# Second attention: full-array maximum products, halves of K and Q copied by DMA

**Profiler page.** The page is one execution under the profiler, slowest core; times in us unless marked ns, Lnnn a source line. Parts: engine busy times, 40 slices in busy tenths (PEclk is TensorE's granted clock), DMA queues, the critical chain, the costliest instruction groups (busy, mean ns, idle before and its releaser), DMA issues.

```text
span 393.2 us, 6450 instructions; the slowest of 8 cores (384.6 to 393.2 us)
## 1 busy us (share of the span) xinstructions
PE 368.7 (94%) x2455; PEld 265.1 (67%) x2455; DVE 262.3 (67%) x537; ACT 209.3 (53%) x391; POOL 161.7 (41%) x130
## 2 busy tenths in 40 slices
PE   6899999999999989999869999898999999997994
PEld 2465555555557778878768898766676666775994
DVE  3547656866742569869799989755367777734455
ACT  3346464545443037454249999177357777732321
POOL 1106745785567234235441221340434555652201
PEclk9689999999999999999989999998599999999899
DMA  7885000000000050000162100000000000000000
GB/s 194 233 249 185 0 2 2 0 2 1 2 0 2 15 200 2 2 0 2 40 153 74 40 18 0 2 0 1 0 2 2 0 2 0 2 2 0 2 0 15
DMA packets 11798, 14.23 MB, mean 36 GB/s; under 512 B 6443, under 2 KB 9464, under 8 KB 11256
## 3 DMA queue, kind: packets, MB, share of 16 engines
q1 hardware_dynamic: 11768, 13.83, 12.3%
HBM read 12.64 MB, written 1.18 MB: 35 GB/s over the span
## 4 chain that ended last, share of the span: by engine, by line
PE 78%; DVE 12%; DMA 3%; ACT 3%; issue 1%; POOL 1%; SPq 1%; DVEq 0%; ACTq 0%
PE ps L482 74%; DVE res L1589 2%; PE ps L894 2%; DMA arena<-wvA_dram 1%; PE ps L587 1%; DVE stats L1321 1%; DMA arena_r<-k_scratch 1%; DVE x L1335 1%; DVE minus_max L1406 1%; DVE mv L1324 1%; PE ps L503 1%; ACT arena_r L1100 1%; DMA k_scratch<-arena 1%; ACT arena L1142 1%; DVE res L1723 1%
## 5 line engine op out<-in xcount | busy, mean ns | idle before, releaser
L482 PE MATMUL ps<-arena_r 64*128 64x512 f32 (+3 forms) x608 | 119.7, 387 | 8.0 <-DMA arena_r<-k_scratch 3.1
L482 PEld LDWEIGHTS ps<-arena_r 64*128 64x128 f32 (+2 forms) x608 | 71.9, 190 | 44.7 <-issue 24.7
L1142 ACT ACTIVATE arena<-ps 128x1024 f32<-128x1024 f32 (+1 forms) x56 | 53.9, 962 | 57.9 <-PE ps L482 53.9
L354 POOL TENSOR_TENSOR arena<-arena 128x1024 f32<-128x1024 f32 x23 | 54.8, 2382 | 31.7 <-ACT arena L1142 30.3
L482 PE MATMUL ps<-wD_h,wqB_h 128*128 128x384 f32 x245 | 58.4, 348 | 0.0
L482 PE MATMUL ps<-arena 128*64 128x512 f32 (+2 forms) x288 | 55.3, 502 | 0.0
L1406 DVE TENSOR_REDUCE minus_max<-ps 128x1 f32<-128x512 f32 x64 | 41.1, 684 | 18.9 <-PE ps L482 18.5
L482 PEld LDWEIGHTS ps<-wD_h,wqB_h 128*128 128x128 f32 x245 | 44.8, 194 | 3.2 <-issue 0.2
L1279 ACT ACTIVATE arena<-ps,negm 128x512 f32<-128x512 f32 x64 | 43.0, 719 | 3.7 <-DVE negm L1665 3.7
L1665 DVE TENSOR_REDUCE negm<-ps 128x1 f32<-128x512 f32 x64 | 39.9, 680 | 3.1 <-PE ps L482 2.9
L482 PE MATMUL ps<-keyh,att_w 128*128 128x256 f32 (+2 forms) x128 | 39.3, 372 | 0.2
(11 more groups left out here) (212 smaller groups left out, 602.1 us busy)
## 6 DMA issues: line engine op xcount, KB each, us to landing
gate_up<-gate_up_dram SPq DMA_DIRECT2D x1, 2304.0 KB, 12.8
downF<-downF_dram SPq DMA_DIRECT2D x1, 1152.0 KB, 15.1
arena_r<-q_scratch SPq DMA_DIRECT2D x4, 256.0 KB
arena_r<-k_scratch SPq DMA_DIRECT2D x8, 128.0 KB
arena<-wvA_dram SPq DMA_DIRECT2D x2, 256.0 KB, 5.8
arena<-w1C_dram SPq DMA_DIRECT2D x1, 512.0 KB, 7.3
att_wo<-woA_dram SPq DMA_DIRECT2D x1, 512.0 KB, 6.6
w2C<-w2C_dram SPq DMA_DIRECT2D x1, 512.0 KB, 5.9
```

Of the source, the lines that this page charges most:

```text
L354: nc.gpsimd.tensor_tensor(acc[p % 2], first, pt[(TT * p + k) % SLOTS], ALU.add).then_inc(s["padd"], 1)
L482: return pe.matmul(out, lhsT, rhs, start=start, stop=stop, skip_group_check=True)
L1142: nc.scalar.activation(pt[i % SLOTS][0:n, 0:2 * width].rearrange("p (hh t) -> p hh t", hh=2), ps[0:n, 0:2, 0:width], ACT.Exp).then_inc(s[" ...
```

**Timings so far.**

- median of 3 runs: 392.92 us (391.35 to 394.27)
- profiled execution, its time: 395.46 us
- span of its slowest core (core 5): 393.2 us
- spans of the 8 cores: 384.6 to 393.2 us
- mean granted TensorE clock, by core: 0.960 to 0.986
- PE busy: 368.7 us (94%)
- DVE / ACT / POOL busy: 262.3 / 209.3 / 161.7 us
- the chain that ended last: PE 78%, DVE 12%, DMA 3%, ACT 3%
- DMA share in stage E: 0.00 to 0.01

**Reference program.**

```
xn = layernorm(x); ln = layernorm(latents)
q = ln @ Wq
k, v = split(concat([xn, ln]) @ Wkv, 2)
logits = einsum('bhld,bhsd->bhls', q * scale, k * scale)
w = softmax(logits)                      # over 589 keys
out = einsum('bhls,bhsd->bhld', w, v) -> (B, L, 1024) @ Wo
```

**Patch.** In stage E alone:

- The tiles of the maximum take both halves of the partitions: K1 (hi twice) against Q1 (hi and lo). The 589 keys are covered by two products of 296 columns (three are computed twice) in place of 512 and 78. Tiles go head by head.
- ACT no longer duplicates K1's half (`k_dup`) and Q2's half (`q_dup`), nor does DVE for the first pair. SyncE issues four DMAs per pair for it, within SBUF, one for each head of K1 and Q2. A tile waits for its head's K1 half and for Q's lo part, which DVE makes before K's.
- In the loop the first tile of pair p+1 comes behind the last weighted values and sums of pair p-1.
- Before the loop, pair 1's projections and ACT's copies of them stand amid the value products in place of behind them.

```diff
+MAX_W = 296
 # SyncE
+            for p in range(PAIRS):
+                for hh in range(2):
+                    sp.wait_ge(s["k_hi"], 2 * p + hh + 1)
+                    if p >= 1:
+                        sp.wait_ge(s[f"k_dup{hh}"], 16 * p)
+                    k1 = K1[p % 2][hh]
+                    sp.dma_start(k1[other_half[hh]].bitcast(F32), k1[own_half[hh]].bitcast(F32)).then_inc(s[f"k_dup{hh}"], 16)
+                sp.wait_ge(s["q_hi"], p + 1)
+                if p >= 1:
+                    sp.wait_ge(s["q_dup"], 32 * p)
+                for hh, r in enumerate(own_half):
+                    sp.dma_start(Q2[p % 2][hh][r].bitcast(F32), Q1[p % 2][hh][r].bitcast(F32)).then_inc(s["q_dup"], 16)
 # TensorE
                 def max_tile(p, i):
 
+                    hh, q = divmod(i, 2)
                     if i == 0:
-                        pe.wait_ge(s["k_hi"], p + 1)
                         pe.wait_ge(s["q_hi"], p + 1)
-                    q, hh = divmod(i, 2)
-                    r = own_half[hh]
-                    query = Q1[p % 2][hh][r, tok[q]]
+                        pe.wait_ge(s["q_lo"], p + 1)
+                    if q == 0:
+                        pe.wait_ge(s[f"k_dup{hh}"], 16 * (p + 1))
+                    query = Q1[p % 2][hh][:, tok[q]]
 ...
-                    mm(ps[:, 6, :], query, K1[p % 2][hh][r, 0:T])
-                    ins = mm(ps[:, 7, 0:CPAD], query, K1[p % 2][hh][r, T:T + CPAD])
+                    mm(ps[:, 6, 0:MAX_W], query, K1[p % 2][hh][:, 0:MAX_W])
+                    ins = mm(ps[:, 7, 0:MAX_W], query, K1[p % 2][hh][:, KEYS - MAX_W:KEYS])
 ...
-                    for g in range(3):
+                    for g in range(4):
                         value(g)
                     for i in range(n_max):
                         max_tile(0, i)
-                        for g in range(7 * i // n_max, 7 * (i + 1) // n_max):
-                            value(3 + g)
+                        if i < 2:
+                            value(4 + i)
+                        if i == 2:
+                            project_k(1)
+                            project_q(1)
+                    for g in range(6, 2 * nk):
+                        value(g)
                     max_rows(0)
-                    project_k(1)
-                    project_q(1)
 ...
                         score(p, 0)
-                        if ahead:
-                            max_tile(p + 1, 0)
                         if p >= 1:
                             weigh(p - 1, 2)
                             total(p - 1)
                         if p == last:
                             project_chunk(4)
+                        if ahead:
+                            max_tile(p + 1, 0)
                         score(p, 1)
 # ScalarE
                 for g in range(2 * nk):
 ...
-                    if stage == "E" and g == nk - 1:
-                        k_dup(0)
+                    if stage == "E" and g == 6:
+                        k_hi(1)
+                        q_hi(1)
 ...
-                if stage == "E":
-                    k_hi(1)
-                    q_hi(1)
 ...
-                        if ahead:
-                            k_dup(p + 1)
                         prob(p, 1)
-                        if ahead:
-                            q_dup(p + 1)
 # VectorE
-                    src = ps[:, 6:8, :].rearrange("p b c -> p (b c)")[:, 0:KEYS]
-                    v.tensor_reduce(minus_max[:, q, at:at + 1], src, AX, ALU.max, negate=True).then_inc(s["negmax"], 1)
+                    v.tensor_reduce(minus_max[:, q, at:at + 1], ps[:, 6:8, 0:MAX_W], mybir.AxisListType.XY, ALU.max, negate=True
+                                    ).then_inc(s["negmax"], 1)
 ...
-                    max_tile(0, 0)
+                    q_lo(0)
                     k_lo(0, 0)
-                    max_tile(0, 1)
                     k_lo(0, 1)
-                    max_tile(0, 2)
-                    q_lo(0)
-                    max_tile(0, 3)
-                    q_dup(0)
+                    for i in range(n_max):
+                        max_tile(0, i)
                     max_rows(0)
 ...
                         if ahead:
+                            q_lo(p + 1)
                             k_lo(p + 1, 0)
                             max_tile(p + 1, 0)
                             k_lo(p + 1, 1)
-                            q_lo(p + 1)
                             max_tile(p + 1, 1)
```

More of the change, by code:

```diff
@@ L224, in build @@
         PAIR = "v_mm v_act qk_mm k_hi q_hi k_lo q_lo max negmax mt score prob padd pv z sum recip over norm proj"
-        att = {"A": sems("A", PAIR + " mrow"), "E": sems("E", PAIR + " k_dup q_dup mrow0 mrow1 keys")}
+        att = {"A": sems("A", PAIR + " mrow"), "E": sems("E", PAIR + " k_dup0 k_dup1 q_dup mrow0 mrow1 keys")}
         B_ = sems("B", "pad fold kv ksplit kb v vzero vm q_mm q_hi q score sub prob tr pt pv sum over resid proj")
@@ L310, in _ @@
                     sp.dma_start(qk_parts[2 + u % 2][2 * DB * n:2 * DB * n + 2 * DB].bitcast(F32), src).then_inc(D_[f"qk{u}"], 16)
+            s, (K1, _, Q1, Q2) = att["E"], OPERANDS["E"]
+            for p in range(PAIRS):
[10 more added lines that the diff above has]
+                    sp.dma_start(Q2[p % 2][hh][r].bitcast(F32), Q1[p % 2][hh][r].bitcast(F32)).then_inc(s["q_dup"], 16)
             for t in range(OTT):
@@ L613, in score @@
                     if step == 0:
-                        pe.wait_ge(s["k_dup"], p + 1)
                         pe.wait_ge(s["k_lo"], p + 1)
@@ L627, in score @@
                         if step == 0 and j == 0:
-                            pe.wait_ge(s["q_dup"], p + 1)
+                            pe.wait_ge(s["q_dup"], 32 * (p + 1))
                         for hh in range(2):
@@ L1099, in k_hi @@
                     for hh, r in enumerate(own_half):
-                        ins = nc.scalar.copy(K1[p % 2][hh][r], k_bank[r])
-                    ins.then_inc(s["k_hi"], 1)
+                        nc.scalar.copy(K1[p % 2][hh][r], k_bank[r]).then_inc(s["k_hi"], 1)
                 def q_hi(p):
@@ L1110, in q_hi @@
                     ins.then_inc(s["q_hi"], 1)
[L1112 to L1121, removed]
                 def max_rows(p):
@@ L1386, in q_lo @@
                     ins.then_inc(s["q_lo"], 1)
[L1388 to L1391, removed]
                 def max_rows(p):
```

**Outcome.** The edit saved 1.5% of the run time.

The changed kernel took 387.3 us (median of 4 runs, 385.79 to 390.0) against 393.0 us before; the ratio is 0.985, with a 95% interval of 0.980 to 0.990. In a second comparison it took 387.5 us, ratio 0.985 (0.976 to 0.994). So it is 5.7 us faster. Medians from here on are of executions in which neither die ran slower than the other, and of the one profiled execution with a slower die (half-height products with the old start) only the four cores of the other die are read.

The account below looks back on a forecast made before the run. The prediction took PE to bound stage E. From 392.9 us it took 7 us for the tiles (7.5 less some 0.5 of new waits) and 3 us for the clock: 382.9, given as 383.0 us, range 377.5 to 390.

Parts of the forecast that it names:

- PE bounds the stage, so what its sequence sheds comes off the end: Stage E: PE is busy from end to end once the loop runs, so work it sheds shortens the total time.
- A tile (the two products of one maximum) gets 0.3 us shorter, 25 tiles count, 7.5 us: Stage E's maxima: a tile costs 0.57 us, 592 full-height columns 0.27 us; about 25 of 32 tiles gain, 7.5 us.
- Less some 0.5 us of new waits: Stage E: new waits take some 0.5 us off the 7.5 us gained on the tiles.
- The wait for ACT at the start moves and shrinks, and the low stretch goes with it, at slightly more than even odds: Stage E's start: PE's 1.27 us wait shrinks to perhaps 1 us elsewhere; low clock goes or shortens, 5 x 0.55, say 3 us.
- ACT's and VectorE's copies are off the path: Stage E: the copies that ACT and DVE no longer make are off the path; no gain was counted for them.
- The DMAs have room: Stage E: K's copies end 1.3 us behind 305.10, and the tile follows some 2 us later.

**Why the prediction was right in direction and about half in size.**

**Main cause.** The kernel became 5.7 us faster (ratio 0.985). Some 3.4 us of this is a shorter sequence of TensorE's own work in stage E, and the other 2.3 us is, by difference, less time at the low clock. The sequence is shorter because the products for the maxima now use all 128 partitions: with the height alone put back to 64, everything else as changed, the kernel took 392.0 us against 387.5 beside it, and stage E on cores with a clock of 1.00 throughout took 95.5 us against 91.2. The clock is better because either of two edits, the full height or the new start of the stage, keeps the long low stretch away; the table shows both. The last column is the mean over all cores and all executions, from first to last instruction.

| kernel | time, median | stage E, clock 1.00 throughout | stage E with one low stretch of 3.4 us | mean clock |
|---|---|---|---|---|
| before | 393.0 us | no such core | no such core | 0.975 |
| changed | 387.5 us | 91.1 to 91.2 us | no such core | 0.981 |
| height alone put back | 392.0 us | 95.5 to 95.6 us | no such core | 0.982 |
| old start alone put back | 387.4 us | no such core | 93.0 us | 0.983 |
| height and start put back | 397.1 us | no such core | 98.1 us | 0.972 |
| both, and the new waits taken out | 393.5 us | 94.5 us | 95.9 us | 0.976 |

**First, the loop.** A product of 64 partitions amid products of 128 makes the next weights load late: they began with their product after 0.18 us of idle time, where at one height they load 0.14 us ahead. A pair of heads took 10.15 us at half height and 9.53 us at full height, on every core, whether ACT had the copies or not. Over the loop that is 3.7 us (five periods 0.62 to 0.63 us shorter, one 0.55), and the tiles ahead of the loop and in its first pair give 0.7 us more.

**Second, the clock.** Before, TensorE worked at 1.2 GHz for 10 to 14 us after the first scores on seven of the eight cores. At full height no core of 24 in three profiled executions had such a long stretch, though in one of those kernels PE waited 2.34 us on a stretch where it had waited 1.27. At half height 12 of 28 had it: 7 of 8 before, 2 of 4 and 3 of 8 in the two kernels with the old start, and none of 8 with the new start. So it came only where half height and the old start met, with the new waits or without, and the means of the table say the same of the executions that were not profiled. A long stretch of about 10.5 us cost some 4.2 us of stage E, read from two groups of cores of one execution. What in the work the clock answers to is open.

**The terms of the forecast** (383.0 us, range 377.5 to 390):

- *PE bounds the stage, so what its sequence sheds comes off the end.* Right: the loop is PE busy from end to end in both kernels, and the pair period shrank with the products.
- *A tile (the two products of one maximum) gets 0.3 us shorter, 25 tiles count, 7.5 us.* This step missed in size: the height is worth 4.4 us of stage E, 0.63 us for each pair in the loop. It took two products of 296 columns at the pace of one of 512 (0.27 us). In the loop they took 0.38 us from start to start, so a tile gave 0.2 us (0.46 + 0.11 before, 0.38 after). Such a tile there loads its own weights only when it begins (both at 306.12 us); where they were loaded 0.23 us ahead, at 260.99 for a tile at 261.22 us, it took 0.28 us. Besides, the transposes behind the last tile came 0.1 us later in the loop (0.94 us from the third product behind the tile to the weighted values, 0.85 before), where PE reaches them before the last maximum is there.
- *Less some 0.5 us of new waits.* This missed by half: it was 1.0 us. Half-height products with the new waits and the new start took 95.5 us of stage E, and with neither 94.5, both at full clock. The term is a difference of two. The waits for Q's lo part and the DMA, with VectorE's order at the start, cost 2.2 us of stage E when put in on their own (95.9 to 98.1 us), and the moved projections give about half of it back (98.1 us with a low stretch of 3.4 us, worth 1.4 us, against 95.5 without one).
- *The wait for ACT at the start moves and shrinks, and the low stretch goes with it, at slightly more than even odds.* The stretch went, on every core profiled, but the link to the wait is not shown. The longest wait did shrink, from 1.27 to 0.74 us, and at half height the new start was enough to keep the stretch away. But total idle time of PE in the stage rose from 1.9 to 3.7 us, and with the old start, which has a 2.34 us wait, full-height products still had no long stretch and the time was the same (387.4 us). The forecast didn't link the height to the clock, so that this term came out near its size (2.3 us for 3) is in part luck. The Trainium skill, "TensorE: Matmul & The Clock Gate", section "HAM oscillation — how this bites in real kernels", puts a fall of the clock down to idle gaps of the engine; two cores of one execution with the same waits of 1.16, 0.81 and 2.3 us and the same clock until then, one with 10.5 us at 1.2 GHz and one with 3.5 us, show that here the gaps didn't decide alone.
- *ACT's and VectorE's copies are off the path.* Right: with the copies by DMA and half-height products, the old start and no new waits, the time was that of before (ratio 1.000), although ACT had about 17 us less to do.
- *The DMAs have room.* Right in the loop and at the new start, where no product waits for them; they land in 2.0 to 2.3 us. With the old start, two products waited 1.2 and 2.3 us for them. The Trainium skill, "DMA: Bandwidth & Descriptors", section "Anatomy of one DMA — SWDGE (gpsimd) path", gives about 2.0 us as the fixed cost of a transfer that GpSimd issues; these, issued by SyncE, took no less.

The whole comes to about 3.4 us of sequence (4.4 less 1.0) and, of the measured 5.7, some 2.3 us left for the clock, where 7 and 3 were forecast. The cores say the same: their mean span went from 387.7 us (28 executions) to 382.6 us (8), 5.1 us, at a mean clock of 0.975 and 0.981. In the profiled executions the clock's part is larger, up to 5 us on a core; the profiled one of the kernel before had the lowest mean clock of 29 executions, 0.969.

**What to carry to other kernels.**

Where a short product of 64 partitions stands amid products of 128, count the late weights behind it, and not its columns alone: if the other half can hold something harmless, here Q's lo part, the product of full height is cheaper. When a change touches several waits and the clock at once, make the small table of both edits: here neither column alone told that the moved projections are worth 5.1 us with half-height products (397.1 to 392.0, most of it clock) and nothing with full-height ones (387.4 and 387.5). And read a low clock on all cores and in all stages before blaming a wait for it: a short low stretch that one edit brought into stage E was missing behind it.

**What the runs showed of the hardware that was not expected.**

- The granted clock differed between cores of one execution that had the same program and, to 0.01 us, the same two waits just before: 0.61 and 1.00 over the same ten microseconds, 48 and 71 products. Another two, with the same clock of 1.00 for the 20 us before as well, fell for 10.5 and for 3.5 us.
- The clock can stay at 1.2 GHz while PE is busy without a gap: before, core 5 had 10.00 of 10 us busy at 0.50 between 275 and 285 us. In stage E that lasted so long only where some products had half height and the stage had its old start.
- Two products of 296 columns took 0.38 us together, start to start of the next, where their weights began to load with them, and 0.28 us where they had been loaded ahead; one of 512 takes 0.23 us.
- Splitting 590 columns as 512 + 78 or as 296 + 296 made no difference at half height: a pair took about 10.15 us in both.
